# Two of sixteen weight steps multiplied from unsplit operands, with the splits of W reordered and sums moved from VectorE to GpSimd

### Which function is being tuned?

```python
lora_delta = lora_B @ lora_A * (LORA_ALPHA / LORA_RANK)        # rank 64
cb = codebook / jnp.clip(jnp.max(jnp.abs(codebook)), 1e-08)
scale = jnp.exp(scale_log)
wg = (weight + lora_delta).reshape(O, I // GROUP, GROUP)
normalized = wg / scale
thresholds = (cb[:-1] + cb[1:]) * 0.5
quantized = cb[jnp.searchsorted(thresholds, normalized, side='left')]
w_q = (((quantized - normalized) + normalized) * scale).reshape(O, I)
x1 = x + x @ (w_q + lora_delta).T                               # first layer
A, Bm = lora_A1[adapter], lora_B1[adapter]                      # rank 16, one of 16 for each batch
out = x1 + x1 @ W + (x1 @ A) @ Bm                               # second layer
```

### What was edited?

Steps 0 and 1 no longer go through the splits. TensorE multiplies `quan` by the staged W in plain float32 (`whole`, 8 products in place of 24 for each step) and by an unsplit copy of A (`whole_u`, with one new copy by ScalarE to lay A out). The split parts of W's tiles 0 to 3 are then wanted only from step 4 on and are made last. `weigh` of steps 4, 5 and 6 goes from VectorE to GpSimd, and steps 8 and 12 are folded too, which gives GpSimd one more sum for each and takes `plus_norm` of those steps from VectorE. The orders of the four engines' lists are changed to suit: the low-rank product of step 8 now follows all of step 3, all four `take_m` of a quarter follow `high_weff(m - 2, 0)`, and at p = 6 GpSimd makes `low_weff(4)` ahead of `weigh(7)` and `normalise(7)`. The core of the diff:

```diff
-        sb(raws, "below_ut", [P, DT, NB * R1], f32)
+        a1_whole = sb(raws, "a1_whole", [P, DT, NB * R1], f32)
...
-        BY_POOL = [B0[1], B0[2], W[0], W[1], A0[1], W[2], W[3], A1, W[4], W[5], W[6], W[7]]
+
+        WHOLE = 2
+        SPLITS = [B0[0], A0[0], B0[1], B0[2], A0[1], W[4], W[5], W[6], A1, W[7], W[0], W[1], W[2], W[3]]
+        BY_POOL = [B0[1], B0[2], A0[1], W[4], W[5], W[6], A1, W[7], W[0], W[1], W[2], W[3]]
         BY_VECTOR = [B0[0], A0[0]]
 
...
-        SUM_BY_V = (0, 3, 4, 5, 6)
+        SUM_BY_V = (0, 3)
 
         NORM_BY_A = (4, 5, 6, 9, 13, 15)
 
 
 
-        FOLDED = (7, 9, 10, 11, 13, 14, 15)
+        FOLDED = tuple(range(7, STEPS))
...
             load_w(3)
+            load_w(4)
+            load_w(5)
             sp.wait_ge(ids_in, 16)
             for b in range(NB):
                 load_a1(b)
-            for t in range(4, DT):
+            for t in range(6, DT):
                 load_w(t)
...
-            low(W[0])
-            low(W[1])
             weigh(2)
             normalise(2)
             diag(2)
             diag(3)
-            low_weff(0)
             low(A0[1])
-            normalise(3)
             diag(4)
             diag(5)
-            low(W[2])
-            low(W[3])
-            low_weff(1)
-            low(A1)
+            low(W[4])
+            normalise(3)
+            low(W[5])
             diag(6)
             diag(7)
-            low(W[4])
-            low(W[5])
+            weigh(4)
+            low(W[6])
+            low(A1)
+            low(W[7])
+            weigh(5)
+            low(W[0])
             low_weff(2)
-            low(W[6])
-            low(W[7])
+            low(W[1])
+            weigh(6)
+            low(W[2])
             low_weff(3)
+            low(W[3])
             add_eye(5)
             for p in range(6, STEPS):
+                if p == 6:
+                    low_weff(p - 2)
                 if p + 1 < STEPS:
                     weigh(p + 1)
                     normalise(p + 1)
-                low_weff(p - 2)
+                if p > 6:
+                    low_weff(p - 2)
 
...
+                if q == 0:
+
+                    low_wait(act, A1)
                 half = ((b11_raw, b12_raw) if q < 2 else (b21_raw, b22_raw))[bank % 2]
                 a.activation(half[:, q % 2 * QI + bank // 2, :], acc[bank][:], ACT.Copy).then_inc(m_raw, 1)
...
-            masks(0, range(1, 4))
+            masks(0, range(1, NM))
+            copy_delta(2)
+            high(A0[1])
+            masks(1, range(NM))
+            copy_delta(3)
+            masks(2, range(0, 2))
+            high(W[4])
+            high(W[5])
+
+            stage_wait(act, A1)
+            a.activation(a1_whole[:].rearrange("p t (b r) -> p t b r", b=NB), staged(A1), ACT.Copy).then_inc(a1_turned, 1)
+            masks(2, range(2, NM))
+            copy_delta(4)
+            high(W[6])
+            high(A1)
+            masks(3, range(0, 3))
+            high(W[7])
+            masks(3, range(3, NM))
+            copy_delta(5)
             high(W[0])
-            masks(0, range(4, NM))
-            copy_delta(2)
-            masks(1, range(0, 2))
+            high_weff(2, 0)
             high(W[1])
-            masks(1, range(2, 4))
-            high_weff(0, 0)
-            high_weff(0, 1)
-            masks(1, range(4, NM))
-            copy_delta(3)
-            for piece in (A0[1], A1, W[2]):
-                high(piece)
-            masks(2, range(NM))
-            high_weff(1, 0)
-            copy_delta(4)
-            high(W[3])
-            high_weff(1, 1)
-            copy_delta(5)
-            high(W[4])
-            masks(3, range(0, 3))
-            high(W[5])
-            masks(3, range(3, NM))
-            copy_delta(6)
+            high_weff(2, 1)
             normalise(4)
             masks(4, range(0, 2))
-            high_weff(2, 0)
-            high_weff(2, 1)
+            high(W[2])
+            copy_delta(6)
             masks(4, range(2, NM))
-            for piece in (W[6], W[7]):
-                high(piece)
+            high_weff(3, 0)
+            high(W[3])
+            high_weff(3, 1)
+            normalise(5)
+            masks(5, range(0, 3))
             copy_delta(7)
-            normalise(5)
-            high_weff(3, 0)
-            masks(5, range(0, 1))
-            high_weff(3, 1)
-            masks(5, range(1, NM))
+            masks(5, range(3, NM))
             copy_delta(8)
             normalise(6)
+
+            masks(6, range(0, 2))
             for m in range(6, STEPS):
 
                 ended = m // NJ - 1 if m % NJ == 2 else None
                 older = m // NJ - 1 if m >= 7 and m % NJ == 3 and m < 17 else None
                 oldest = m // NJ - 2 if m >= 8 and m % NJ == 0 and m < 18 else None
-                if ended == 2:
-
+                high_weff(m - 2, 0)
+                if ended is not None:
                     for bank in range(4):
                         take_m(ended, bank)
-                high_weff(m - 2, 0)
                 if m >= 7 and m + 2 < STEPS:
...
+                    if m == 9:
+                        masks(m + 1, range(0, 2))
                 else:
-                    masks(m, range(0, 2))
-                    if ended < 2:
-                        take_m(ended, 0)
-                        take_m(ended, 1)
-                        masks(m, range(2, 3))
-                        take_m(ended, 2)
-                        take_m(ended, 3)
-                    else:
-                        masks(m, range(2, 3))
                     high_weff(m - 2, 1)
-                    masks(m, range(3, 5))
+                    masks(m, range(2 if ended < 2 else 0, 5))
                     take_ut(ended)
...
-                    if k >= 3:
+                    if k >= 3 + WHOLE:
                         weff_hi_wait(dve, k - 3)
                         weff_lo_wait(dve, k - 3)
+                    elif k >= 3:
+
+                        dve.wait_ge(whole_mm, k - 3 + 1)
+                        weff_used_wait(dve, k - 3)
                     if k in DIAGONAL:
                         dve.wait_ge(eye_added, OP * (DIAGONAL.index(k) + 1))
...
-            for n in range(2, 7):
+
+            for n in range(2, 5):
                 count(1, n)
-                if n == 5:
+            for k in (1, 2, 3):
+                count(k, 5)
+                if k == 1:
                     weigh(3)
-
-            WEIGH_AT = {2: 3, 3: 0, 4: 0}
-            for i in range(2, STEPS + 1):
+                count(k, 6)
+                count(k + 1, 0)
+                minus_norm(k)
+                count(k + 1, 1)
+                plus_norm(k)
+                dequantise(k, 0)
+                dequantise(k, 1)
+                count(k + 1, 2)
+                dequantise(k, 2)
+                count(k + 1, 3)
+                dequantise(k, 3)
+                count(k + 1, 4)
+            for n in range(5, 7):
+                count(4, n)
+            for i in range(5, STEPS + 1):
 
                 count(i, 0)
...
-                if k == 0:
-                    low_wait(pe, A1)
                 if first and q:
                     pe.wait_ge(ut_sb, q)
                 for t in range(OP):
                     o = j * OP + t
                     hi, lo = weff_hi[:, k % 3, t, :], weff_lo[:, k % 3, t, :]
-                    t_.matmul(ps_u[:, 0:QC], a1_hi[:, o, :], hi, start=first and t == 0, stop=False)
+                    t_.matmul(ps_u[:, 0:QC], a1_hi[:, o, :], hi, start=first and t == 0 and q > 0, stop=False)
                     t_.matmul(ps_u[:, 0:QC], a1_lo[:, o, :], hi, start=False, stop=False)
                     last = t_.matmul(ps_u[:, 0:QC], a1_hi[:, o, :], lo, start=False,
...
-            def accumulate_by_parts(k):
-
-                banks = [(i, h) for i in range(QI) for h in range(2)]
+            def high_by_high(k):
+
                 for t in range(OP):
                     weff_hi_wait(pe, k, t)
                     high_wait(pe, W[k * OP + t])
-                    for i, h in banks:
+                    for i, h in [(i, h) for i in range(QI) for h in range(2)]:
                         t_.matmul(acc[2 * i + h][:], weff_hi[:, k % 3, t, i * P:(i + 1) * P],
-                                  w_hi[:, k * OP + t, h * HB:(h + 1) * HB], start=k == 0 and t == 0, stop=False)
+                                  w_hi[:, k * OP + t, h * HB:(h + 1) * HB], start=False, stop=False)
+
+            def whole(k, t):
+
+                weff_wait(pe, k, t)
+                pe.wait_ge(diag_added, k * OP + t + 1)
+                for i, h in [(i, h) for i in range(QI) for h in range(2)]:
+                    last = t_.matmul(acc[2 * i + h][:], quan[:, k, block_of(t, i)],
+                                     stage[:, slot(W[k * OP + t]), h * HB:(h + 1) * HB], start=k == 0 and t == 0,
+                                     stop=False)
+                if t == OP - 1:
+                    last.then_inc(whole_mm, 1)
+
```

(70 more changed lines are left out.)

### What does the profiler show before the change?

One profiled execution on the slowest core, in us unless ns is written; L12 is line 12 of the kernel. 1 busy time (PEld: TensorE's weight loads), 2 busy tenths in 40 slices (PEclk: granted clock), 3 DMA queues, 4 the chain that ended last, 5 costly groups with the idle time before them and its releaser, 6 DMA issues.

```text
span 313.6 us, 4611 instructions
## 1 busy us (share of the span) xinstructions
PE 293.8 (94%) x1415; PEld 247.0 (79%) x1415; DVE 252.5 (81%) x421; ACT 176.1 (56%) x297; POOL 112.1 (36%) x103
## 2 busy tenths in 40 slices
PE   1395989999999999999999999999999999999996
PEld 1294878788888778888888888888888888888885
DVE  6899999999999999999996956928838649559341
ACT  3898999999899798586143413413505323234100
POOL 0899989799699957332000000000000000000000
PEclk9999799999999999999999999999999999999999
DMA  6964210111114000053028091370560640821202
GB/s 189 364 209 179 70 34 13 57 34 33 33 37 167 1 2 0 0 153 117 0 76 262 1 306 29 88 247 0 141 193 0 200 134 0 289 45 51 85 33 101
DMA packets 13476, 31.17 MB, mean 99 GB/s; under 512 B 2323, under 2 KB 7955, under 8 KB 12435
## 3 DMA queue, kind: packets, MB, share of 16 engines
q1 hardware_dynamic: 13458, 30.98, 31.6%
HBM read 22.58 MB, written 8.39 MB: 99 GB/s over the span
## 4 chain that ended last, share of the span: by engine, by line
PE 64%; DVE 15%; POOL 8%; issue 6%; ACT 5%; DMA 1%; DVEq 0%; SPq 0%; POOLq 0%; ACTq 0%
PE acc L1501 11%; PE acc L1500 11%; PE acc L1499 11%; DVE q_ps L1028 9%; PE q_ps L1499 5%; PE q_ps L1500 5%; PE q_ps L1501 5%; PE ps_u L1486 5%; PE acc L1380 5%; ACT mask L682 3%; PE acc L1388 2%; PE acc L1505 2%; POOL weff_lo L557 2%; POOL norm L530 2%; DVE q_ps L1023 1%
## 5 line engine op out<-in xcount | busy, mean ns | idle before, releaser
L1028 DVE SCALAR_TENSOR_TENSOR q_ps<-mask,dcb,q_ps 128x512 f32<-128x512 uint8 x96 | 71.7, 747 | 2.4 <-ACT mask L682 0.8
L682 ACT ACTIVATE mask<-norm,negbrk 128x512 uint8<-128x512 f32 x96 | 62.9, 718 | 1.2 <-DVE norm L1001 1.1
L1380 PE MATMUL acc<-w_hi,weff_hi 128*128 128x512 f32 x96 | 38.1, 397 | 1.0 <-ACT b_raw L698 0.6
L1380 PE MATMUL acc<-w_lo,weff_hi 128*128 128x512 f32 x96 | 37.5, 391 | 0.0
L1388 PE MATMUL acc<-w_hi,weff_lo 128*128 128x512 f32 x128 | 32.1, 393 | 0.0
L863 ACT ACTIVATE p_hl<-ps_u 128x256 fp32r<-128x256 f32 x8 | 3.1, 382 | 44.2 <-PE ps_u L1486 44.2
L557 POOL TENSOR_TENSOR weff_lo<-quan,weff_hi 128x256 fp32r<-128x256 f32 x32 | 24.1, 770 | 9.8 <-ACT weff_hi L691 9.6
L829 ACT ACTIVATE s_hi<-s_whole 128x1024 fp32r<-128x1024 f32 x8 | 8.5, 1064 | 32.8 <-DVE s_whole L1145 32.8
L1388 PEld LDWEIGHTS acc<-w_hi,weff_lo 128*128 128x128 f32 x128 | 23.2, 188 | 4.7 <-POOL weff_lo L557 0.4
L1499 PE MATMUL acc<-t_hi,s_hi 128*128 128x512 f32 x64 | 24.9, 389 | 0.0
L1500 PE MATMUL acc<-t_lo,s_hi 128*128 128x512 f32 x64 | 24.9, 389 | 0.0
(11 more groups left out here) (181 smaller groups left out, 819.2 us busy)
## 6 DMA issues: line engine op xcount, KB each, us to landing
x_raw<-xT SPq DMA_DIRECT2D x8, 1024.0 KB, 5.8
y_out<-y SPq DMA_DIRECT2D x14, 512.0 KB, 2.9
stage<-w SPq DMA_DIRECT2D x8, 512.0 KB, 6.0
b_raw<-lora_b SPq DMA_DIRECT2D x64, 64.0 KB, 3.7
wraw<-weight SPq DMA_DIRECT2D x14, 256.0 KB, 3.0
y_out<-y SPq DMA_DIRECT2D x3, 256.0 KB, 2.0
stage<-weight SPq DMA_DIRECT2D x2, 256.0 KB, 6.1
stage<-lora_a SPq DMA_DIRECT2D x8, 64.0 KB, 2.9
```

The costliest lines, as they stand in the source:

```text
L682: a.activation(mask[:, k % 2, i, :], norm[:, k % NN, :], ACT.Sign, bias=negbrk[:, i + 1:i + 2]).then_inc(mask_ready, 1)
L1028: v.scalar_tensor_tensor(out=bank, in0=mask[:, k % 2, n - 1, :], scalar=dcb[:, n:n + 1], in1=bank, op0=ALU.mult, op1=ALU.add).then_inc(sel ...
L1380: t_.matmul(acc[2 * i + h][:], weff_hi[:, k % 3, t, i * P:(i + 1) * P], w[:, j * OP + t, h * HB:(h + 1) * HB], start=j == 0 and n == 0 and ...
```

### How long did it take before?

| what | value |
|---|---|
| time, median of 3 runs | 315.91 us (315.7 to 316.06) |
| time of the profiled execution | 315.45 us |
| its span | 313.6 us |
| PE busy (TensorE matmul) | 293.8 us, 94% |
| DVE busy (VectorE) | 252.5 us, 81% |
| ACT busy (ScalarE) | 176.1 us, 56% |
| POOL busy (GpSimd) | 112.1 us, 36%, nearly all of it in the first 150 us |

### What did the forecast say?

It took TensorE, gapless from 57 to 109 us, as the bound, so the end moves with its start of step 4 and its feeding. About +1.1 us on TensorE, with up to 1 us of stalls, gave 317.2 us, range 314.0 to 319.6.

### Faster or slower?

Change in run time: +0.96%.

The changed kernel takes 318.87 us against 315.84 us, 3.03 us more: ratio 1.0096, 95% interval 1.0083 to 1.0108. The span of the profiled execution went from 313.6 to 316.9 us.

What follows compares the result with a forecast made beforehand.

Steps and rivals of the forecast that it cites:

- up to 1 us of stalls for low halves: TensorE waiting for GpSimd's low halves, with GpSimd falling behind in steps 5 to 8: up to 1 us.
- two folds give back 0.8 us: Two folds give back 0.8 us of VectorE starting step 7 almost 2 us late.
- the chain that delays step 4: ScalarE's copy of step 8's low-rank product at 53.8 us, normalising, masks, then step 4's first split at 56.6 instead of 53.5.
- The forecast of 1.1 us on TensorE: Sum of the delays on TensorE, about +1.1 us, before up to 1 us of stalls for low halves.
- almost 2 us of VectorE: GpSimd's sum of step 7 waits behind step 4's second split, so VectorE starts step 7 almost 2 us late.
- the unsplit products are off the path: TensorE's unsplit products cost more per column; 3.7 us put on four, fitting before step 2 is ready at about 37 us.
- the wait of 0.4 us at step 12: TensorE's only wait from 57 to 109 us before the change, 0.4 us, said to be for VectorE's step 12.
- Added sums: GpSimd's three added weight sums, 1.30 us each, placed ahead of the low half of step 3.

Runs made afterwards that it cites:

- the three orders put back: Changed kernel with GpSimd's step 7 sum before step 4's low half, earlier low-rank products of steps 7 and 8, and bank copies in pairs: 315.16 us, ratio 0.9989.

### Why was the prediction wrong in size?

The forecast was 317.2 us, slower by 1.3 us; the change made it slower by 3.03 us. The direction held, and the delays it named are there. The step that failed is its sum: it followed VectorE, took back 0.8 us for the two folds, and put GpSimd's lateness at up to 1 us of stalls without adding it up. GpSimd set the time, 2.7 us late by step 7, and the folds made it later.

- **Main cause: GpSimd waits in the wrong place and then sets the end.** In the changed kernel GpSimd's list has the low half of step 4 ahead of the sum, fold and normalising of step 7. It idles 3.85 us for ScalarE's first split of step 4 and, once it has the second, works without idle time until 116.5 us. With that one order put back the kernel took 317.4 us against 318.87 (315.89 us in the execution in which the clock did not fall). With 20 filling products in TensorE's gap besides, which keep the clock up, it took 316.17 us. With the orders of the low-rank products and the bank copies put back in place of the filling it took 315.16 us, while the kernel before took 315.84.

- **Mis-sized: "up to 1 us of stalls for low halves".** The prediction named the stall and GpSimd's falling behind, but gave it no sum. The timelines before the change give it (GpSimd, then TensorE):

```profile
57.78 0.74 POOL L557 TENSOR_TENSOR weff_lo<-quan,weff_hi 128x256 fp32r<-128x256 f32 x1 [1.47 <-ACT weff_hi L691]
58.49 1.29 POOL L530 TENSOR_TENSOR norm<-delta,wraw 128x512 f32<-128x512 f32 x1
...
62.21 0.74 POOL L557 TENSOR_TENSOR weff_lo<-quan,weff_hi 128x256 fp32r<-128x256 f32 x1 [0.61 <-ACT weff_hi L691]
...
76.39 1.44 POOL L557 TENSOR_TENSOR weff_lo<-quan,weff_hi 128x256 fp32r<-128x256 f32 x2
79.89 1.98 PE L1388 MATMUL acc<-w_hi,weff_lo 128*128 128x512 f32 x8
```

  Before the change GpSimd finished step 7's low half at 77.83 us and TensorE took it at 79.89, which leaves 2.06 us of slack. After it GpSimd finished at 82.56 us, 4.73 us later. Of that, 4.1 us were there when it began step 8's sum (62.55 us in place of 58.49, with the same work done on step 7 and step 4), and 3.85 of these are the new idle time. Step 8's new fold adds 1.3 us, and 0.6 us that GpSimd had idled later on are taken up. 4.73 less 2.06 is 2.7 us, and TensorE began that half 2.72 us later (82.61 us). A wait of 0.55 us for a low-rank copy that now stands behind four bank copies came on top. At step 12 TensorE was 3.3 us late.

- **Wrong in sign: "two folds give back 0.8 us".** On VectorE the fold of step 8 does save a sum: it began step 9 1.23 us late (76.14 in place of 74.91) and step 10 0.82 us late. But VectorE did not set the time. On GpSimd each fold is one more sum of 1.29 us in the stretch without idle time, and with steps 8 and 12 not folded the kernel took 317.47 us, 1.4 us less.

- **Missing: the granted clock.** The sum had nothing for it. TensorE began step 4 0.93 us late (56.42 in place of 55.49 us), after a gap of 2.60 us. In the profiled execution the granted clock then fell to 0.50, and the first eight products started 0.43 us apart in place of 0.23, 1.6 us in all. The kernel before had lost 0.7 us of that in the same eight products too, part of it in a 0.32 us wait for the second pair of banks, so step 5 began 1.91 us late. The Trainium skill (TensorE: Matmul & The Clock Gate, Part 1) names the same two states, 1.2 and 2.4 GHz, with 426.7 ns from start to start for 512 columns in the lower. The trace agrees with 0.43 us. The Trainium skill says in the same part that the moment at which the clock rises varies between runs of one kernel. Here it was the fall that varied: with GpSimd's order put back a gap of 2.60 us was followed by a clock of 1.00 in one execution, while four of the five had a mean clock of 0.994 or 0.995.

- **The two delays lie side by side, and the later one counts.** At step 7's low half TensorE was late by 2.07 us through its own gap and clock (seen with the two folds left out, where GpSimd is in time), and by 2.72 us through GpSimd. So mending the clock alone gave 0.1 us: with the gap filled and the clock at 1.00 throughout the kernel still took 318.77 us, since TensorE then waited longer for GpSimd. Mending GpSimd alone, by its order or by leaving out the folds, stopped near 317.4 us. Both together gave 316.17 us.

- **Right in kind, sized too long: the chain that delays step 4.** The low-rank product of step 8 stands behind step 3, and ScalarE's copy of it, normalising, two masks and the first split follow. The copy was done at 52.96 us (53.8 forecast), the first split began at 55.39 us (56.6 forecast, 53.23 before) and the second at 57.60 (58.9 forecast, 57.29 before). VectorE began step 7 at 62.62 in place of 61.41 us, 1.21 us late where almost 2 had been forecast. Making the low-rank products earlier alone gave 317.67 us. The forecast of 1.1 us on TensorE is near the 0.93 us by which step 4 began late, but by luck: it was worked out as almost 2 us of VectorE less 0.8 us for the folds.

- **Right: the unsplit products are off the path.** Four of them took 3.1 us (3.7 had been put), TensorE was through with steps 0 and 1 by 36 us and waited 0.37 us for ScalarE's first split of step 2.

- **Misread: the wait of 0.4 us at step 12.** It was put down to VectorE. Before the change it was for ScalarE's split, which stood behind four bank copies (2.06 us from 106.91 us on). After the change it is gone, and TensorE waits 0.51 us there for GpSimd's low half.

- **Added sums: free on GpSimd.** The three sums stand ahead of GpSimd's idle time: back on VectorE the kernel took 319.82 us, 1 us more.

What stays open: the edit of the bank copies was not run alone. Together with the earlier low-rank products it is worth about 0.9 us on top of GpSimd's order, comparing executions at a clock of 1.000 (315.89 us in one execution, 314.89 to 315.22 us in seven); how that divides is not shown.

### What carries over to other kernels?

When an instruction that waits for another engine moves up in an in-order list, price it by what is queued behind it: add the idle time and the new work, subtract the slack at the next place where a consumer takes the result, and carry that sum forward as long as the engine has no idle time. Work moved to an engine is free ahead of a wait that it would spend idle anyway, and counts behind it: here two such sums of 1.29 us cost 1.4 us. A loss that is plain in the trace (here a halved clock) may be worth nothing to remove as long as another engine's lateness covers it; remove the two one by one and together.

### What did the runs show of the hardware?

An unsplit float32 product of 512 columns is hardly dearer than its three split ones. The row below is four of them, shown as eight records; the next product starts at 30.66 us, so each took 0.78 us (3.12 us / 4), against about 0.69 us for three float32r products that start 0.23 us apart.

```profile
27.54 3.68 PE L1449 MATMUL acc<-stage,quan 128*128 128x512 f32 x8
```

In these runs a fallen clock cost time only where no later wait took it up. With the three orders put back, the same program took 314.89 to 315.22 us at a mean clock of 1.000 and 316.09 to 316.44 us at 0.995. In the kernel before, the clock fell too, behind the 3.23 us wait for VectorE's sum (us, then busy us of PE, PEld, DVE, ACT and POOL, then PEclk, DMA share, GB/s):

```profile
33.00:34.00 1.00, 1.00 (x4) 0.77 (x3) 0.51 (x2) 1.00 (x3) 1.00 (x3) 0.50 0.00 0
```

There TensorE waited 0.94 us for a split at 41.12 us anyway, and the executions were not sorted by the clock: 315.48 to 315.81 us in three at 1.000, 315.44 to 316.32 us in the others.
